# V projected as K is, from its codes, and all rope sine products on GpSimd, in a fused attention and FFN kernel

## The chip, the core and the metric

The kernel runs on one core of a Trainium2 chip. A core has five engines that each work through a queue of their own: TensorE (PE in the rows; PEld is its weight loads) multiplies matrices into PSUM, VectorE (DVE), ScalarE (ACT) and GpSimd (POOL) work elementwise, and SyncE (SP) issues the DMAs. An engine takes its instructions strictly in the order written, and waits on semaphores. The metric is the device time of one execution in microseconds.

## The reference, cut to what matters

```python
GS, BASE = 128, 10000.0                       # NH, NKV, HD = 32, 8, 128; x is (4, 256, 512)
w = (codes - 8) * repeat(scales, GS, axis=0)  # for q, k, v and o
xn = layernorm(x)
q, k, v = xn @ wq, xn @ wk, xn @ wv           # 32 heads of q, 8 of k and v
q, k = rope(q), rope(k)                       # re = xe*cos - xo*sin, ro = xo*cos + xe*sin
scores = q @ k.T * HD ** -0.5 + causal mask   # four heads of q share one of k and v
s = softmax(scores) @ v @ wo
g = silu(gelu(xn @ inter_w + inter_b) @ output_w + output_b)
return x + s * g
```

## The kernel before

All products are made in fp16 with a split: an operand is a high half, its value rounded to fp16, and a low half, the rest. A product of two split operands takes three matmuls (`product`: high by high, high by low, low by high). The 4-bit codes less 8 are exact in fp16, so K and Q are projected from codes with two matmuls per 128 input rows (`project`): the codes against the high and the low half of the normalised input. Their scales differ for each of the four 128-row slices, so each slice goes to a PSUM bank of its own (two banks, `ps_proj`, alternate; `RING` and `FILLS` give the order in which they are filled). ScalarE scales the first slice into `part` (`first_partial`) and VectorE adds the three others (`add_partial`). The result is transposed, head dimension on partitions, 512 tokens in a row.

V is handled otherwise. ScalarE reads its codes, GpSimd multiplies them by the scales (`scale_v`), ScalarE and GpSimd split the weights (`split_hi_v`, `split_lo_v`). `project_v` then multiplies tokens by weights, four tiles of 128 tokens by 128 columns, four slices and three matmuls each, 48 matmuls for half of the tokens, so that V comes out with tokens on partitions. ScalarE and VectorE split it out of PSUM (`v_split_hi`, `v_split_lo`).

Rope turns a finished tile of K or Q (ten a group: K0, Q0 to Q3 for the first two batches, K1, Q4 to Q7 for the others). GpSimd multiplies `part` by the cosines (`rope_cos`), two DMAs swap the halves of the partitions into `rope_sin`, VectorE multiplies that by the sines (`rope_sin_product`), GpSimd adds (`rope_sum`), ScalarE takes the high half (`rot_hi`), GpSimd the low one (`rot_lo`). `part`, `rope_sin` and `rot` have three slots.

The outer loop is over eight groups, one KV head each with its four query heads; a group also does a part of the FFN (`ffn1`, gelu, `ffn2`; its weights are loaded and split in every second group). `scores`, `mask_max`, `exps`, `prob_hi`, `prob_lo`, a DMA transpose of the probabilities, `attend` and `project_o` follow per batch, and the outputs are accumulated in SBUF. The order of each engine is written out by hand as one loop over turns, in which one group's end overlaps the next one's start; calls for groups that don't exist do nothing, and so the first and last groups run in the same order as the others.

## Time and profile before

| what | value |
|---|---|
| median of 3 runs | 718.21 us (717.5 to 719.09) |
| the profiled execution's own time | 721.68 us |
| its span, first to last instruction | 719.8 us |
| busy: TensorE, VectorE, ScalarE, GpSimd | 668.1, 634.6, 504.7, 418.0 us |
| mean granted TensorE clock | 0.995 of full speed |

Busy time is the time in which an engine had an instruction under way; the rest of the span it waited. Matmuls are pipelined and overlap, so a row's length is more than the place it takes. The rows further down come from the profiled execution.

### The profile page before, as it was taken

What the parts mean: (1) busy time and instruction counts of PE and PEld (TensorE: products, weight loads), DVE (VectorE), ACT (ScalarE), POOL (GpSimd) and SP (SyncE); (2) the same over time, 40 slices, a digit from 0 to 9 for tenths busy, and PEclk for the clock granted to TensorE, in tenths of its full rate; (3) what the DMA queues carried; (4) which work ended last, traced back from release to release, by engine and by line L of the source; (5) the groups of instructions that cost most, each with busy time, mean ns of one, the idle gap of its engine ahead of it and who ended that gap; (6) DMA issues with size and microseconds to landing.
All of it is one profiled execution on the core that took longest, in us unless ns stands there. A gap on an engine that the chain in (4) does not pass through costs nothing.

```text
span 719.8 us, 14582 instructions
## 1 busy us (share of the span) xinstructions
PE 668.1 (93%) x4512; PEld 385.7 (54%) x4512; DVE 634.6 (88%) x1518; ACT 504.7 (70%) x1308; POOL 418.0 (58%) x332
## 2 busy tenths in 40 slices
PE   2878999999999899999999999999999999999975
PEld 2263555746466464855456464665547455574632
DVE  5799989798999989788998998879999998879977
ACT  3578596767869497675867678685976858686761
POOL 2695737486375745767274773848368573748500
PEclk9999999999999999999999999999999999999999
DMA  9447634584356733656356842647345762328425
GB/s 328 158 119 197 166 63 94 121 208 100 89 141 161 198 77 80 154 143 144 73 131 157 205 92 64 148 110 195 79 111 143 202 148 60 86 40 210 69 44 140
DMA packets 139276, 94.38 MB, mean 131 GB/s; under 512 B 105920, under 2 KB 106176, under 8 KB 139200
## 3 DMA queue, kind: packets, MB, share of 16 engines
q1 hardware_dynamic: 139056, 93.38, 53.3%
q8 instruction: 38, 0.62, 0.4%
q14 instruction: 38, 0.31, 0.2%
q10 hardware_dynamic: 144, 0.07, 0.0%
HBM read 45.18 MB, written 2.10 MB: 66 GB/s over the span
## 4 chain that ended last, share of the span: by engine, by line
PE 47%; DVE 26%; issue 9%; ACT 8%; POOL 5%; DMA 3%; SPq 1%; POOLq 0%; ACTq 0%; DVEq 0%
DVE part L867 8%; PE ps_proj L1168 6%; PE ps_proj L1169 5%; PE ps_o L1263 5%; PE ps_o L1265 5%; PE ps_o L1264 5%; DVE rope_sin L875 4%; DVE prob L914 3%; PE ps_proj L1149 3%; PE ps_proj L1151 3%; PE ps_proj L1150 3%; POOL rot L439 3%; DVE w_lo L944 2%; ACT prob L634 2%; DMA rope_sin<-part 2%
## 5 line engine op out<-in xcount | busy, mean ns | idle before, releaser
L431 POOL TENSOR_TENSOR rot<-part,const 128x512 f32<-128x512 f32 x80 | 113.0, 1416 | 90.3 <-DVE part L867 90.3
L867 DVE SCALAR_TENSOR_TENSOR part<-ps_proj,q_scale,part 128x512 f32<-128x512 f32 x192 | 143.1, 746 | 13.4 <-PE ps_proj L1169 9.6
L439 POOL TENSOR_TENSOR rot<-rot,rope_sin 128x512 f32<-128x512 f32 x80 | 103.6, 1296 | 46.8 <-DVE rope_sin L875 46.8
L1168 PE MATMUL ps_proj<-xnT_hi,wq_code 128*128 128x512 f16 x256 | 98.2, 384 | 5.8 <-DVE part L867 4.8
L914 DVE SCALAR_TENSOR_TENSOR prob<-ps_s,rowinv,prob 128x128 f16<-128x128 f32 (+1 forms) x256 | 93.4, 410 | 11.0 <-ACT prob L634 10.2
L1263 PE MATMUL ps_o<-wb_hi,aT_hi 128*128 128x512 f16 x256 | 97.9, 382 | 3.3 <-DVE acc L937 1.7
L1169 PE MATMUL ps_proj<-xnT_lo,wq_code 128*128 128x512 f16 x256 | 97.7, 382 | 0.0
L1264 PE MATMUL ps_o<-wb_lo,aT_hi 128*128 128x512 f16 x256 | 97.6, 381 | 0.0
L1265 PE MATMUL ps_o<-wb_hi,aT_lo 128*128 128x512 f16 x256 | 97.5, 381 | 0.0
L607 ACT ACTIVATE qT_hi<-rot 128x512 f16<-128x512 f32 x64 | 40.5, 633 | 68.7 <-POOL rot L439 68.2
L451 POOL TENSOR_TENSOR qT_lo<-rot,qT_hi 128x512 f16<-128x512 f32 x64 | 78.9, 1236 | 14.1 <-ACT qT_hi L607 14.1
L875 DVE TENSOR_TENSOR rope_sin<-rope_sin,const 128x512 f32<-128x512 f32 x80 | 84.1, 1051 | 3.2 <-DMA rope_sin<-part 3.2
L421 POOL TENSOR_TENSOR wb_lo<-b_stage,wb_hi 128x512 f16<-128x512 f32 x32 | 39.3, 1244 | 75.4 <-ACT wb_hi L562 75.4
L593 ACT ACTIVATE part<-ps_proj,q_scale 128x512 f32<-128x512 f32 x64 | 43.8, 685 | 44.1 <-PE ps_proj L1169 43.6
L1149 PE MATMUL ps_proj<-xnT_hi,w_hi 128*128 128x256 f16 x256 | 69.8, 272 | 3.0 <-DVE v_lo L882 3.0
L1151 PE MATMUL ps_proj<-xnT_hi,w_lo 128*128 128x256 f16 x256 | 69.8, 273 | 0.0
L1150 PE MATMUL ps_proj<-xnT_lo,w_hi 128*128 128x256 f16 x256 | 69.8, 273 | 0.0
L621 ACT ACTIVATE ps_s<-ps_s,negmax 128x128 f32<-128x128 f32 x128 | 43.9, 343 | 32.8 <-DVE negmax L894 32.6
L1150 PE MATMUL ps_s<-kT_lo,qT_hi 128*128 128x128 f16 (+1 forms) x256 | 62.9, 246 | 0.0
L1151 PE MATMUL ps_s<-kT_hi,qT_lo 128*128 128x128 f16 (+1 forms) x256 | 62.3, 246 | 0.0
L634 ACT ACTIVATE prob<-ps_s,rowinv 128x256 f16<-128x256 f32 x128 | 61.3, 479 | 0.0
L894 DVE CUSTOM_DVE_ANT_0 ps_s<-ps_s,const 128x256 f32<-128x256 f32 x128 | 59.5, 465 | 0.0
(112 smaller groups left out, 1822.8 us busy)
## 6 DMA issues: line engine op xcount, KB each, us to landing
code_ring<-codes SPq DMA_DIRECT2D x80, 256.0 KB, 3.4
rope_sin<-part SPq DMA_DIRECT2D x160, 128.0 KB, 2.3
scale_buf<-scales SPq DMA_DIRECT2D x40, 256.0 KB, 5.2
w_stage<-w SPq DMA_DIRECT2D x32, 256.0 KB, 3.0
yacc<-x SPq DMA_DIRECT2D x4, 512.0 KB, 5.5
pT<-prob SPq DMA_TRANSPOSE x64, 3.7
scale_buf<-x SPq DMA_DIRECT2D x1, 1024.0 KB, 5.7
b_stage<-x SPq DMA_DIRECT2D x1, 1024.0 KB, 6.1
```

The lines of the kernel that those rows point to most:

```text
L431: nc.gpsimd.tensor_tensor(rot[:, n % SLOTS, :], part[:, n % SLOTS, :], cos_t, ALU.mult).then_inc(cos_done, 1)
L439: nc.gpsimd.tensor_tensor(rot[:, n % SLOTS, :], rot[:, n % SLOTS, :], rope_sin[:, n % SLOTS, :], ALU.add).then_inc(rope_done, 1)
L867: nc.vector.scalar_tensor_tensor(out=part[:, n % SLOTS, :], in0=ps_proj[k % 2][:, :], scalar=scale, in1=part[:, n % SLOTS, :], op0=ALU.mul ...
L875: nc.vector.tensor_tensor(rope_sin[:, n % SLOTS, :], rope_sin[:, n % SLOTS, :], sin_t, ALU.mult).then_inc(sin_done, 1)
L914: last = nc.vector.scalar_tensor_tensor(out=prob16[:, p, 1, i, c], in0=ps_s[h][:, c], scalar=rowinv[:, h, st:st + 1], in1=prob16[:, p, 0, ...
L1150: nc.tensor.matmul(out, lh, rl, start=False, stop=False)
L1151: last = nc.tensor.matmul(out, ll, rh, start=False, stop=stop and k == n - 1)
L1168: nc.tensor.matmul(ps_proj[k % 2][:, :], w, xnT_hi[:, k, tokens], start=True, stop=False)
L1169: nc.tensor.matmul(ps_proj[k % 2][:, :], w, xnT_lo[:, k, tokens], start=False, stop=True).then_inc(fill_done, 1)
L1263: nc.tensor.matmul(ps_o[:, :], aT_hi[:, b % 2, h, q], wb_hi[:, h, :], start=h == 0, stop=False)
L1264: nc.tensor.matmul(ps_o[:, :], aT_hi[:, b % 2, h, q], wb_lo[:, h, :], start=False, stop=False)
L1265: last = nc.tensor.matmul(ps_o[:, :], aT_lo[:, b % 2, h, q], wb_hi[:, h, :], start=False, stop=h == HPG - 1)
```

## The change

**V.** Its codes become `wv_code` in one ScalarE read; the steps that scaled and split the weights on ScalarE and GpSimd are gone, and so are the loads of V's scales as rows (they come once, as columns, `v_scale`). `project_v` works as `project` does: per slice two matmuls with 512 columns into alternating banks, 8 per half. ScalarE scales the first slice into `vT` (one buffer), VectorE adds three (`v_add_partial`), ScalarE splits off the high half and GpSimd the low one, and a DMA transposes both (128 x 1024, 16-bit) into `v16`, which `attend` waits for. **Sines.** All ten sine products of a group are GpSimd's. **Order.** All engines' orders are new: groups 0 and 7 have orders of their own, and between them the loop runs in another order than before. V's halves now stand between projections of Q.

```diff
-SCALED = ["V", "B0", "B1", "B2", "B3"]
+SCALED = ["B0", "B1", "B2", "B3"]
-FILLS = ["K0", "Q0", "Q1", "Q2", "Q3", "V0", "V1", "F0", "K1", "Q4", "Q5", "Q6", "Q7", "F1"]
+FILLS = ["K0", "Q0", "Q1", "V0", "Q2", "Q3", "F0", "K1", "Q4", "Q5", "V1", "Q6", "Q7", "F1"]
+SINES_ON_POOL = ["K0", "Q0", "Q1", "Q2", "Q3", "K1", "Q4", "Q5", "Q6", "Q7"]
...
+            def transpose_v(g, m):
+                if not exists(g):
+                    return
+                sp.wait_ge(v_lo_done, 2 * g + m + 1)
+                after(sp, pv_done, 2 * unit(g - 1, 2 * m + 1) + 2)
+                sp.dma_start_transpose(v16[:, m, :, :, :].rearrange("p s t n -> p (s t) n"),
+                                       vT16[:, m, :, :].rearrange("p s n -> p (s n)")).then_inc(v_landed[m], 16)
...
+            def v_split_lo(g, m):
+                if not exists(g):
+                    return
+                pool.wait_ge(v_hi_done, 2 * g + m + 1)
+                nc.gpsimd.tensor_tensor(vT16[:, m, 1, :], vT[:, :], vT16[:, m, 0, :], ALU.subtract
+                                        ).then_inc(v_lo_done, 1)
...
+            def rope_sin_product(g, name):
+                if not exists(g):
+                    return
+                n = tile(g, name)
+                pool.wait_ge(swap_landed[n % SLOTS], 32 * (n // SLOTS) + 32)
+                nc.gpsimd.tensor_tensor(rope_sin[:, n % SLOTS, :], rope_sin[:, n % SLOTS, :], sin_t, ALU.mult
+                                        ).then_inc(sin_done[1], 1)
...
+            def v_first_partial(g, m):
+                if not exists(g):
+                    return
+                act.wait_ge(v_filled, 4 * (2 * g + m) + 1)
+                after(act, v_lo_done, 2 * g + m)
+                nc.scalar.activation(vT[:, :], ps_proj[0][:, :], ACT.Copy, scale=v_scale[:, KT_D * g:KT_D * g + 1]
+                                     ).then_inc(v_first_read, 1)
+
+            def v_split_hi(g, m):
+                if not exists(g):
+                    return
+                act.wait_ge(v_added, 3 * (2 * g + m) + 3)
+                after(act, v_landed[m], 16 * g)
+                nc.scalar.activation(vT16[:, m, 0, :], vT[:, :], ACT.Copy).then_inc(v_hi_done, 1)
...
+            def v_add_partial(g, m, k):
+                if not exists(g):
+                    return
+                dve.wait_ge(v_filled, 4 * (2 * g + m) + k + 1)
+                if k == 1:
+                    dve.wait_ge(v_first_read, 2 * g + m + 1)
+                else:
+                    dve.wait_ge(v_added, 3 * (2 * g + m) + k - 1)
+                nc.vector.scalar_tensor_tensor(out=vT[:, :], in0=ps_proj[k % 2][:, :],
+                                               scalar=v_scale[:, KT_D * g + k:KT_D * g + k + 1], in1=vT[:, :],
+                                               op0=ALU.mult, op1=ALU.add).then_inc(v_added, 1)
...
-                last.then_inc(v_done, 1)
...
+            def project_v(g, m, k):
+                if not exists(g):
+                    return
+                bank_free(pe, g, f"V{m}", k)
+                pe.wait_ge(v_read, g + 1)
...
+                w, tokens = wv_code[:, P * k:P * k + P], slice(512 * m, 512 * m + 512)
+                nc.tensor.matmul(ps_proj[k % 2][:, :], w, xnT_hi[:, k, tokens], start=True, stop=False)
+                nc.tensor.matmul(ps_proj[k % 2][:, :], w, xnT_lo[:, k, tokens], start=False, stop=True
+                                 ).then_inc(v_filled, 1)
...
-                pe.wait_ge(v_lo_done, 2 * g + b // 2 + 1)
+                pe.wait_ge(v_landed[b // 2], 16 * g + 16)
```

Three places of the new order, without waits. The first is the start of TensorE's program, where `ps_s` and `ps_pv` rows are transposes of the input and `wk_code` rows the first K tile. Before:

```order
L1277 MATMUL ps_s<-const,acc 128x128 x16
L1277 MATMUL ps_pv<-const,acc 128x128 x4
L1277 MATMUL ps_o<-const,acc 128x128 x4
L1168 MATMUL ps_proj<-xnT_hi,wk_code 128x512
L1169 MATMUL ps_proj<-xnT_lo,wk_code 128x512
```

Now:

```order
L2376 MATMUL ps_s<-const,acc 128x128 x16
L2271 MATMUL ps_proj<-xnT_hi,wk_code 128x512
L2272 MATMUL ps_proj<-xnT_lo,wk_code 128x512
...
L2376 MATMUL ps_pv<-const,acc 128x128 x4
L2271 MATMUL ps_proj<-xnT_hi,wq_code 128x512
```

The K tile moved ahead of the transposes of the fifth and sixth token tiles, which now stand behind it and behind two Q tiles.

The second is GpSimd in the middle of a group, from K1's cosine product on (`part` by `const` is a cosine, `rope_sin` by `const` a sine, `rot` by `rope_sin` the sum). Before:

```order
L431 TENSOR_TENSOR rot<-part,const 128x512 x2
L439 TENSOR_TENSOR rot<-rot,rope_sin 128x512
L431 TENSOR_TENSOR rot<-part,const 128x512
L451 TENSOR_TENSOR kT_lo<-rot,kT_hi 128x512
L439 TENSOR_TENSOR rot<-rot,rope_sin 128x512
```

Now:

```order
L582 TENSOR_TENSOR rot<-part,const 128x512
L572 TENSOR_TENSOR wb_lo<-b_stage,wb_hi 128x512
L589 TENSOR_TENSOR rope_sin<-rope_sin,const 128x512
L598 TENSOR_TENSOR rot<-rot,rope_sin 128x512
L582 TENSOR_TENSOR rot<-part,const 128x512
L610 TENSOR_TENSOR kT_lo<-rot,kT_hi 128x512
L589 TENSOR_TENSOR rope_sin<-rope_sin,const 128x512
L598 TENSOR_TENSOR rot<-rot,rope_sin 128x512
```

The sine stands between a tile's cosine and its sum, and one split of the output weights came between too.

The third is GpSimd at the end of Q7 in the same group (`vT` is the low half of V's second half, `b_stage` the next group's output weights). Before:

```order
L439 TENSOR_TENSOR rot<-rot,rope_sin 128x512
L451 TENSOR_TENSOR qT_lo<-rot,qT_hi 128x512
L399 TENSOR_TENSOR v_stage<-v_stage,scale_buf 128x512
L431 TENSOR_TENSOR rot<-part,const 128x512
L406 TENSOR_TENSOR wv_lo<-v_stage,wv_hi 128x512
```

Now:

```order
L589 TENSOR_TENSOR rope_sin<-rope_sin,const 128x512
L598 TENSOR_TENSOR rot<-rot,rope_sin 128x512
L610 TENSOR_TENSOR qT_lo<-rot,qT_hi 128x512
L557 TENSOR_TENSOR vT<-vT 128x512
L565 TENSOR_TENSOR b_stage<-b_stage,scale_buf 128x512
L582 TENSOR_TENSOR rot<-part,const 128x512
```

The weights' scaling and split are gone; the split of V itself stands behind Q7's, one row ahead of the next group's work.

## Rows read from the trace of the kernel before

**Rows 1.** The page: busy us (share) xinstructions, and TensorE's tenths in 40 slices.

```profile
PE 668.1 (93%) x4512; PEld 385.7 (54%) x4512; DVE 634.6 (88%) x1518; ACT 504.7 (70%) x1308; POOL 418.0 (58%) x332
...
PE   2878999999999899999999999999999999999975
```

**Rows 2.** Windows: stretch, us, busy us (count) of PE, PEld, DVE, ACT, POOL, clock, DMA.

```profile
0.00:19.40 19.40, 5.42 (x25) 4.95 (x26) 10.60 (x34) 6.76 (x12) 5.83 (x12) 1.00 0.91 334
19.40:48.40 29.00, 22.20 (x158) 10.70 (x157) 25.79 (x39) 17.19 (x35) 21.11 (x16) 0.94 0.43 125
48.40:98.40 50.00, 44.83 (x298) 26.45 (x299) 45.51 (x114) 37.60 (x100) 32.82 (x27) 1.00 0.62 156
98.40:179.90 81.50, 81.12 (x563) 47.86 (x561) 70.30 (x178) 59.56 (x159) 50.76 (x40) 1.00 0.54 124
179.90:265.70 85.80, 82.21 (x563) 47.08 (x561) 81.15 (x186) 63.38 (x167) 52.01 (x40) 1.00 0.56 136
...
515.60:601.50 85.90, 82.28 (x563) 47.24 (x562) 81.45 (x186) 63.47 (x167) 52.02 (x40) 1.00 0.55 136
601.50:680.00 78.50, 78.20 (x544) 46.15 (x542) 68.58 (x169) 55.84 (x151) 49.95 (x39) 1.00 0.45 99
680.00:719.80 39.80, 27.87 (x133) 12.30 (x131) 30.80 (x71) 18.10 (x48) 0.00 (x0) 0.96 0.37 88
```

**Rows 3.** The timeline of PE, two places: start us, us, what.

```profile
206.13 0.22 PE L1149 MATMUL ps_proj<-wv_hi,xnT_hi 128*128 128x128 f16 x1 [0.69 <-DVE part L867]
...
208.81 0.22 PE L1149 MATMUL ps_s<-kT_hi,qT_hi 128*128 128x128 f16 x1
...
301.79 0.38 PE L1263 MATMUL ps_o<-wb_hi,aT_hi 128*128 128x512 f16 x1
...
302.87 0.38 PE L1265 MATMUL ps_o<-wb_hi,aT_lo 128*128 128x512 f16 x1
```

**Rows 4.** Groups by line and shape: busy us, mean ns | idle before.

```profile
L867 DVE SCALAR_TENSOR_TENSOR part<-ps_proj,q_scale,part 128x512 f32<-128x512 f32 x192 | 143.1, 746 | 13.4 <-PE ps_proj L1169 9.6 <-ACT part L593 0.3
...
L875 DVE TENSOR_TENSOR rope_sin<-rope_sin,const 128x512 f32<-128x512 f32 x80 | 84.1, 1051 | 3.2 <-DMA rope_sin<-part 3.2
...
L621 ACT ACT_TABLE_LOAD x17 | 21.8, 1283 | 0.3
...
L882 DVE SCALAR_TENSOR_TENSOR v_lo<-ps_proj,v_hi 128x512 f16<-128x512 f32 x16 | 10.9, 684 | 4.9 <-ACT v_hi L614 4.9
```

**Rows 5.** By tile rope_sin: ns min/median/max, first and last start; landing in us.

```profile
L295 SPq DMA_DIRECT2D rope_sin<-part x80: 461/467/1108, 24.0 to 669.7; - x80
L296 SPq DMA_DIRECT2D rope_sin<-part x80: 477/597/1363, 24.6 to 670.2; - x80
L875 DVE TENSOR_TENSOR rope_sin<-rope_sin,const x80: 673/1090/1559, 28.1 to 672.9; 128x512 f32<-128x512 f32 x80
L439 POOL TENSOR_TENSOR rot<-rot,rope_sin x80: 1262/1271/1725, 29.8 to 674.5; 128x512 f32<-128x512 f32 x80
...
DMA to landing us min/median/max: 2.2/2.3/6.8
```

**Rows 6.** The timeline of DVE, then of POOL, same microseconds.

```profile
124.22 0.69 DVE L875 TENSOR_TENSOR rope_sin<-rope_sin,const 128x512 f32<-128x512 f32 x1
...
123.15 1.17 POOL L451 TENSOR_TENSOR qT_lo<-rot,qT_hi 128x512 f16<-128x512 f32 x1
124.27 1.77 POOL L431 TENSOR_TENSOR rot<-part,const 128x512 f32<-128x512 f32 x1
```

**Rows 7.** The timeline of DVE, then of PE twice, first group.

```profile
14.86 0.69 DVE L850 SCALAR_TENSOR_TENSOR xnT_lo<-ps_s,xnT_hi 128x512 f16<-128x512 f32 x1 [0.16 <-ACT xnT_hi L680]
...
19.39 0.63 PE L1168 MATMUL ps_proj<-xnT_hi,wk_code 128*128 128x512 f16 x1
...
48.35 0.27 PE L1149 MATMUL ps_proj<-xnT_hi,w_hi 128*128 128x256 f16 x1 [2.15 <-DVE v_lo L882]
```

**Rows 8.** The page's DMA issues: median us to landing.

```profile
pT<-prob SPq DMA_TRANSPOSE x64, 3.7
```

More of the change, by code:

```diff
@@ new lines, in _ @@
+            swap(7, "Q4")
+            swap(7, "Q5")
+            transpose_prob(7, 1, 0)
+            transpose_prob(7, 1, 1)
+            swap(7, "Q6")
+            swap(7, "Q7")
+            load_x_again(7, 1)
+            transpose_prob(7, 2, 0)
+            transpose_v(7, 1)
+            transpose_prob(7, 2, 1)
+            transpose_prob(7, 3, 0)
+            transpose_prob(7, 3, 1)
+            store(7, 0)
+            store(7, 1)
+            store(7, 2)
+            store(7, 3)
+            store(7, 4)
@@ L389, in _ @@
+            store(7, 5)
+            store(7, 6)
+            store(7, 7)
             sp.wait_ge(out_landed, 16 * TT)
@@ L791, in _ @@
[L791 to L804 removed]
+                read_b(turn, 2)
@@ new lines, in _ @@
+            project_v(0, 1, 2)
+            project_v(0, 1, 3)
+            ffn2(0, 0, 0, 0)
+            project(0, "Q6", 0)
+            project(0, "Q6", 1)
+            attend(0, 1, 0)
+            project(0, "Q6", 2)
+            project(0, "Q6", 3)
+            ffn2(0, 0, 0, 1)
+            project(0, "Q7", 0)
+            scores(0, 2, 0)
+            project(0, "Q7", 1)
+            project(0, "Q7", 2)
+            scores(0, 2, 1)
+            ffn2(0, 0, 1, 0)
+            project(0, "Q7", 3)
@@ new lines, in _ @@
+            project_v(1, 0, 0)
+            project_o(0, 2, 1, 1)
+            project_v(1, 0, 1)
+            project_v(1, 0, 2)
+            project_v(1, 0, 3)
+            ffn2(0, 1, 0, 0)
+            project(1, "Q2", 0)
+            project(1, "Q2", 1)
+            attend(0, 3, 0)
+            project(1, "Q2", 2)
+            project(1, "Q2", 3)
+            ffn2(0, 1, 0, 1)
+            project(1, "Q3", 0)
+            project(1, "Q3", 1)
+            scores(1, 0, 0)
+            project(1, "Q3", 2)
@@ new lines, in _ @@
+            project_o(6, 0, 1, 1)
+            project_v(6, 1, 1)
+            project_v(6, 1, 2)
+            ffn2(6, 0, 0, 0)
+            project_v(6, 1, 3)
+            project(6, "Q6", 0)
+            ffn2(6, 0, 0, 1)
+            project(6, "Q6", 1)
+            scores(6, 2, 0)
+            project(6, "Q6", 2)
+            project(6, "Q6", 3)
+            ffn2(6, 0, 1, 0)
+            project(6, "Q7", 0)
+            project(6, "Q7", 1)
+            attend(6, 1, 0)
+            project(6, "Q7", 2)
```

2118 lines of the change are left out of this document (1696 added, 422 removed).

## The prediction

> **What bounds the kernel now.** I read the page first. TensorE is busy 668.1 of 719.8 us, VectorE 634.6, ScalarE 504.7, GpSimd 418.0, and TensorE's slices stand at 9, with one 8, from the fifth to the third from the end [rows 1]. So TensorE comes first and VectorE right behind it. An average hides stages, so I cut the span into stretches, each but the first and the last two from one group's K0 projection to the next, the first group cut again at its first FFN product [rows 2]. The reader should see three kinds. In one kind of group (98.4 to 179.9, and two more, from 265.7 and from 434.3) TensorE is busy 81.1 of 81.5 us: little but its own work sets the time. In the other kind (179.9 to 265.7, the last of three from 515.6), where both FFN weights are split, VectorE is busy 81.2 of 85.8 us and TensorE loses 3.6: there VectorE's queue sets the pace. At the two ends TensorE idles: 14.0 us before the first projection, 6.8 and 5.2 in the first group, 11.9 in the last 39.8.
>
> **TensorE.** What a matmul costs is the distance from its start to the next start, not its row's length, since rows overlap. Half a group's V takes 48 matmuls with 128 columns, from 206.13 to the scores at 208.81: 2.68 us [rows 3]. The new `project_v` does the half in eight with 512 columns; five such of the output projection take 301.79 to 302.87, so 0.216 each [rows 3], and eight 1.73 us. Saved: 0.95 a half, 1.9 a group, **15.2 us** over 16 halves. This lies on the path wherever TensorE has no idle time.
>
> **VectorE.** It loses 80 sine products, 84.1 us, and 16 V splits of 684 ns, 10.9 us. It gains 48 scaled adds out of PSUM like those of Q, at 746 ns: 35.8 us [rows 4]. Net -59.2 us, 7.4 a group. A group with weight splits falls from 81.2 to 73.8 us, clearly below TensorE's 79 to 80, so the 3.6 us lost there should mostly go.
>
> **GpSimd.** The two products per group that made V's weights become two V splits, form for form, so they cancel. The ten sines per group are new on this engine; it has not done that product, but the sum has the same shape and operands of the same kinds: 1.27 us median, 1.73 at most [rows 5]. I take 1.27, since the excess over it comes from VectorE: a sine starts on VectorE at 124.22 and lasts 0.69, and the GpSimd product beside it, started at 124.27, lasts 1.77, half a us over its usual length [rows 6]. Gone from VectorE, the sine can't do that. So GpSimd goes from 50.8 to 63.5 us a group, 68.1 at the high bound, inside TensorE's 79. What counts is the order: from the first K1 matmul to the last of Q7 the new program holds 99 matmuls with 512 columns, 21 with 256 and 12 with 128, which I put at 0.216, 0.108 (half of it) and 0.056 (2.68/48): 24.4 us. The five tiles need 3 x 1.27 + 1.17 (a split beside no two-input operation of VectorE) [rows 6] = 5.0 us each on GpSimd, 24.9. GpSimd thus keeps step with TensorE but has no slack there; it catches up in the 6.7 us without projections that follow. Each sine also waits for its swap: 2.3 us to land [rows 5], of which the cosine ahead of it covers 1.27. I charge **+3 us** for scores that come late (bounds 0 to 8, one us a group).
>
> Against this move speaks the Trainium skill, Perfetto Trace Analysis, Optimizing Scalar/DVE Operations: the two engines share an SBUF port, so shifting work between them might not help. The trace agrees that they collide: the sine on VectorE ranges from 673 to 1559 ns [rows 5]. By that rule VectorE's relief would be lost, and the time would be that of the first rival below; by the trace most of the collision leaves with the sine, as 64 two-input operations out of SBUF (weight and FFN splits) remain of 144.
>
> **ScalarE and queues.** The order of ScalarE has 14 more table loads (34 before, 48 now), at 1283 ns [rows 4] 18 us, and eight more copies, each shorter than such a load: at most 28 us, 3.5 a group on 59.6 to 63.4 [rows 2], hidden below 79; without that cover it would be the 28. The sync queue loses eight scale loads and gains 16 transposes of V, two thirds as large as those of the probabilities, which land in 3.7 us [rows 8]. The second half's transpose is the tight one: on GpSimd its split stands behind Q7's, so 1.17 + 3.7 = 4.9 us must pass between Q7's split and the attention of batch 2. The new TensorE order has 5.4 us there (three scores, one FFN1 piece, two output halves, at the prices above). I charge nothing; bounds 0 and a second transpose ahead of it, 3.7 - 0.5 = 3.2 a group.
>
> **First and last group.** The first K0 matmul was at 19.39, behind eight further transposes of x; it needs the last `xnT_lo` of the first four, done at 14.86 + 0.69 = 15.55 [rows 7]. In the new order it stands ahead of those transposes: up to 3.8 us. The first FFN product started at 48.35 after a wait for VectorE [rows 7]; the second V half, formerly ahead of it, is moved behind. Against this, GpSimd must now do two rope tiles' sines before the first scores. I take **-5 us** (bounds 0, and 10, which is 3.8 and most of the 6.8 idle). For the tail **-2** of the 11.9 idle (bounds 0 and 5): the chain from softmax over transpose, attention and output to the store stays.
>
> **The sum**, on the profiled span of 719.8: three plain groups and the piece from 601.5 to 680, 4 x 1.9 = -7.6. Three groups with weight splits: floor 81.5 - 1.9 = 79.6, ceiling 85.8 - 1.9 = 83.9; I take 80.6 (nearest the plain groups, with one us of waits), -5.2 each, -15.6. First group -1.9 - 5. Tail -2. GpSimd +3. Together -29.1: 690.7. That execution's own time is 721.7, 1.9 over its span, and 3.5 over the median of the runs, 718.2; so 690.7 + 1.9 - 3.5 = **689**. With all low bounds: -7.6 - 18.6 - 11.9 - 5 = -43, 675. With the high ones but for the two late-work rivals: -15.2 + 8 = -7, 711.
>
> **Rivals.**
> *VectorE gets no relief*. If each of the 64 remaining splits waits for a whole GpSimd product more, 1.27 us, that is 81 us, more than the 59 set free. Then only the matmuls' 15.2 count: 718.2 - 15.2 = 703. For it: the 0.5 us of [rows 6]. Against: the PSUM operations, most of VectorE's work, stay at 746 and 684 ns with GpSimd running. Chance 0.12.
> *V arrives late.* 3.2 us a group at batch 2's attention: 689 + 26 = 715, about 705 if only half the groups show it. For: the sync queue is in order. Against: 0.5 us in hand. 0.08.
> *GpSimd sets the pace*, the slow side. Place: sine, sum and split of each tile in one in-order queue. If each tile exposes its swap (2.3 less 1.27, and 1.06 for the two issues, 467 and 597 ns in rows 5) and ScalarE's copy (about 0.7), that is 2.8 x 10 on 63.5: 91.5 a group against 83.7 now (the mean of 81.5 and 85.8); seven times 7.8 on 718, less the 7 of the two ends, 766. It decides from 2.0 us per tile on, where 63.5 + 20 reaches 83.7; just past it the time is 725 to 740. For: no slack in the dense stretch. Against: the cosines of the next tile stand between. 0.08.
> *Better than forecast*, ends at their low bounds, under 680: 0.10.
>
> **How the numbers follow.** The forecast, 680 to 700, has 0.58; the remaining 0.04 is cancelling into no change. A measurement of this kernel can tell about 0.2%. Faster 0.88, same 0.04, slower 0.08. The range 676 to 711 leaves out the slow side, part of the late V and the very best.
>
> **What would show it.** Right: TensorE's matmuls 640 fewer; groups of 79 to 81 us of one kind only, TensorE idle under 2 in each; VectorE near 575 and GpSimd near 520 us in all, sums and sines at 1.27; first K0 matmul near 15.6. Wrong: TensorE waiting for `qT_lo` or for V's transpose before batch 2 in every group; hT and weight splits on VectorE near 2 us; GpSimd without idle time; the first FFN product not before 46.

## The result and the profile after

The changed kernel takes 709.55 us (median, 707.6 to 710.26), the kernel before 718.65 beside it; the ratio is 0.9869, 95% interval 0.9842 to 0.9895. So it is faster by 1.3%, where 4% were forecast: 709.55 lies within the stated range, just under its upper end, and of the 29 us forecast 9.1 came.

The profiled execution has a span of 707.6 us, 12.2 less than that of before. The page's first rows, which answer to [rows 1]:

```profile
PE 657.8 (93%) x3872; PEld 348.8 (49%) x3872; DVE 581.0 (82%) x1470; ACT 531.6 (75%) x1330; POOL 515.2 (73%) x412
...
PE   2778999999999999999998999999999999999886
```

The 640 matmuls are gone and VectorE and GpSimd stand near the loads foreseen (575 and 520). The stretches, as in [rows 2], cut again at each group's first K0 matmul (columns: start and end, us, busy us of PE, PEld, DVE, ACT, POOL with counts, clock, DMA share and rate):

```profile
15.70:92.10 76.40, 63.84 (x353) 32.70 (x354) 60.29 (x137) 56.35 (x132) 67.46 (x54) 0.93 0.66 169
92.10:170.20 78.10, 76.81 (x463) 41.35 (x462) 62.73 (x167) 58.13 (x154) 58.28 (x48) 1.00 0.52 127
170.20:253.60 83.40, 80.95 (x483) 42.55 (x482) 72.49 (x181) 67.61 (x170) 65.11 (x51) 1.00 0.57 140
253.60:334.80 81.20, 80.41 (x483) 42.89 (x481) 64.69 (x172) 62.67 (x160) 61.55 (x51) 1.00 0.56 130
334.80:419.50 84.70, 81.14 (x480) 42.57 (x480) 71.81 (x180) 67.72 (x169) 65.34 (x51) 1.00 0.60 138
...
501.00:584.90 83.90, 81.10 (x482) 42.64 (x480) 72.33 (x181) 68.00 (x171) 65.62 (x51) 1.00 0.60 139
```

There are still two kinds of group. A plain one takes 81.2 us, where 81.5 less the saved 1.9 would be 79.6; one with weight splits takes 83.4, 84.7 or 83.9, 2.0 to 2.4 less than before, hardly more than the matmuls saved. (The stretch from 92.1 is shorter because 18 matmuls were moved out of it, as told further down.) VectorE fell from 81 to 72 us in the groups with weight splits, and TensorE still idles 2.5 to 3.6 us in them. What ends TensorE's idle time now and before, grouped by line (after the second bar: idle us just ahead of these matmuls and what ended it; the page and the view of lines). Before:

```profile
L1149 PE MATMUL ps_s<-kT_hi,qT_hi 128*128 128x128 f16 (+1 forms) x256 | 56.6, 247 | 2.1 <-POOL qT_lo L451 0.9
L1212 PE MATMUL ps_o<-w_hi,hT_hi 128*128 128x512 f16 x128 | 48.7, 380 | 6.3 <-DVE acc L937 4.2 <-DVE acc L934 1.4 <-DVE yacc L976 0.8
L1149 PE MATMUL ps_proj<-xnT_hi,w_hi 128*128 128x256 f16 x256 | 69.8, 272 | 3.0 <-DVE v_lo L882 3.0
```

After:

```profile
L2252 PE MATMUL ps_s<-kT_hi,qT_hi 128*128 128x128 f16 (+1 forms) x256 | 57.0, 248 | 11.8 <-POOL qT_lo L610 10.7 <-DVE prob L1600 0.2
L2311 PE MATMUL ps_o<-w_hi,hT_hi 128*128 128x512 f16 x128 | 48.7, 380 | 0.4 <-DVE acc L1623 0.4
L2252 PE MATMUL ps_proj<-xnT_hi,w_hi 128*128 128x256 f16 x256 | 70.6, 276 | 2.4 <-DVE w_lo L1630 2.4
L2283 PE MATMUL ps_proj<-xnT_hi,wv_code 128*128 128x512 f16 x64 | 24.4, 381 | 2.9 <-DVE vT L1570 1.7 <-DVE part L1559 0.9
L2344 PE MATMUL ps_pv<-pT,v 128*128 128x512 f16 x64 | 24.3, 379 | 4.1 <-DMA v<-vT 1.6 <-issue 1.0 <-DMA pT<-prob 0.9
```

The FFN output's waits for VectorE's accumulations went, as forecast (6.3 to 0.4); over all its matmuls TensorE's waits for VectorE fell from 20.9 to 14.7 us. In their place the scores wait for the low half of Q from GpSimd: 10.7 us where it was 0.9. The page's chain of the work that ended last shows the same exchange, as shares of the span; before, then after:

```profile
PE 47%; DVE 26%; issue 9%; ACT 8%; POOL 5%; DMA 3%; SPq 1%; POOLq 0%; ACTq 0%; DVEq 0%
```

```profile
PE 48%; POOL 18%; DVE 13%; issue 7%; ACT 7%; DMA 6%; SPq 1%; POOLq 0%; DVEq 0%; ACTq 0%
```

The sine itself is as short as foreseen; its tile's view (ns min/median/max, first and last start) gives

```profile
L589 POOL TENSOR_TENSOR rope_sin<-rope_sin,const x80: 1260/1272/1799, 25.2 to 665.7; 128x512 f32<-128x512 f32 x80
```

but GpSimd's stretch of five rope tiles is not. Its timeline in a group with weight splits, first and last rows of K0 to Q3 (start, us, what, and idle time ahead with what ended it):

```profile
183.85 1.27 POOL L582 TENSOR_TENSOR rot<-part,const 128x512 f32<-128x512 f32 x1 [7.80 <-DVE part L1559]
186.72 1.28 POOL L589 TENSOR_TENSOR rope_sin<-rope_sin,const 128x512 f32<-128x512 f32 x1 [1.60 <-DMA rope_sin<-part]
...
192.11 1.17 POOL L610 TENSOR_TENSOR kT_lo<-rot,kT_hi 128x512 f16<-128x512 f32 x1 [1.21 <-ACT kT_hi L927]
...
206.92 1.72 POOL L582 TENSOR_TENSOR rot<-part,const 128x512 f32<-128x512 f32 x1
...
212.99 2.72 POOL L610 TENSOR_TENSOR qT_lo<-rot,qT_hi 128x512 f16<-128x512 f32 x2
215.67 1.15 POOL L557 TENSOR_TENSOR vT<-vT 128x512 f16<-128x512 f32 x1
```

From 183.85 to 215.71 (212.99 + 2.72) are 31.9 us, against the 24.9 that I had put for five tiles. The difference is a scaling product that stands among them (1.28), waits for the swap and for ScalarE's high half (1.60 and 1.21 above), and rows that run 1.7 us, most of them beside VectorE's weight splits. The stretch that the forecast named, from K1's cosine to Q7's low half, took 30.0 us in this group (227.04 to 257.07). Behind the last low half comes V's split. TensorE waits twice at the end of this stretch:

```profile
214.65 0.23 PE L2252 MATMUL ps_s<-kT_hi,qT_hi 128*128 128x128 f16 x1 [0.41 <-POOL qT_lo L610]
...
215.77 0.23 PE L2252 MATMUL ps_s<-kT_hi,qT_hi 128*128 128x128 f16 x1 [0.45 <-POOL qT_lo L610]
```

### The profile page after: what moved, and what is told of

It is laid out like the page before. It is cut to its first block, busy times and chain, and to the rows that moved or that the text cites. A ratio compares the mean times of both kernels' runs of the same rounds, so it can differ in the third digit from the quotient of the medians.

```text
span 707.6 us, 13475 instructions
## 1 busy us (share of the span) xinstructions
PE 657.8 (93%) x3872; PEld 348.8 (49%) x3872; DVE 581.0 (82%) x1470; ACT 531.6 (75%) x1330; POOL 515.2 (73%) x412
## 4 chain that ended last, share of the span: by engine, by line
PE 48%; POOL 18%; DVE 13%; issue 7%; ACT 7%; DMA 6%; SPq 1%; POOLq 0%; DVEq 0%; ACTq 0%
PE ps_proj L2271 7%; PE ps_proj L2272 6%; POOL rope_sin L589 5%; DMA rope_sin<-part 4%; POOL rot L598 4%; PE ps_o L2362 4%; DVE part L1559 4%; PE ps_o L2364 4%; PE ps_o L2363 4%; POOL qT_lo L610 4%; POOL rot L582 3%; PE ps_s L2252 2%; DVE prob L1600 2%; PE ps_s L2254 2%; PE ps_s L2253 2%
## 5 line engine op out<-in xcount | busy, mean ns | idle before, releaser
L582 POOL TENSOR_TENSOR rot<-part,const 128x512 f32<-128x512 f32 x80 | 109.4, 1368 | 61.1 <-DVE part L1559 61.1
L589 POOL TENSOR_TENSOR rope_sin<-rope_sin,const 128x512 f32<-128x512 f32 x80 | 106.0, 1326 | 24.0 <-DMA rope_sin<-part 23.7
L1600 DVE SCALAR_TENSOR_TENSOR prob<-ps_s,rowinv,prob 128x128 f16<-128x128 f32 (+1 forms) x256 | 91.9, 410 | 19.9 <-ACT prob L961 19.7
L610 POOL TENSOR_TENSOR qT_lo<-rot,qT_hi 128x512 f16<-128x512 f32 x64 | 77.4, 1215 | 13.3 <-ACT qT_hi L927 13.3
L2252 PE MATMUL ps_s<-kT_hi,qT_hi 128*128 128x128 f16 (+1 forms) x256 | 57.0, 248 | 11.8 <-POOL qT_lo L610 10.7
L572 POOL TENSOR_TENSOR wb_lo<-b_stage,wb_hi 128x512 f16<-128x512 f32 x32 | 39.9, 1259 | 29.1 <-ACT wb_hi L882 29.1
```

Of the source, the lines that this page charges most:

```text
L582: nc.gpsimd.tensor_tensor(rot[:, n % SLOTS, :], part[:, n % SLOTS, :], cos_t, ALU.mult).then_inc(cos_done, 1)
L589: nc.gpsimd.tensor_tensor(rope_sin[:, n % SLOTS, :], rope_sin[:, n % SLOTS, :], sin_t, ALU.mult).then_inc(sin_done[1], 1)
L2252: nc.tensor.matmul(out, lh, rh, start=start and k == 0, stop=False)
```

## The experiments

Every run is told by its median and by its ratio to the kernel before, which ran beside it (717.5 to 719.3 us); the changed kernel's ratio is 0.9869. Theory A was the prediction's: VectorE's relief pays, GpSimd costs little. Theory B: GpSimd's in-order queue takes the relief back. Others arose on the way.

**The sines alone, in the old order.** The sine function moves from VectorE to GpSimd, ahead of each sum:

```diff
+                rope_sin_product(turn - 4, "Q4")
                 rope_sum(turn - 4, "Q4")
...
-                rope_sin_product(turn - 7, "Q4")
```

> The kernel before with one part of the change alone: all ten sine products of a group on GpSimd, each just ahead of its sum; V and the order of everything else as before. Theory A (VectorE's relief is worth what it was charged, and the new order loses it): the three groups with weight splits fall from about 86 to 82 or 83 us, in all 706 to 711. Theory B (GpSimd's in-order chain of cosine, sine, sum and split takes the relief back in the form of scores that wait for the low half of Q): the waits on VectorE fall, those on GpSimd rise as much or more, 716 to 726.

Measured: 751.53 us, ratio 1.0475 (1.0461 to 1.0489). The rows of the scores:

```profile
L1149 PE MATMUL ps_s<-kT_hi,qT_hi 128*128 128x128 f16 (+1 forms) x256 | 57.0, 248 | 37.5 <-POOL qT_lo L459 37.4
```

Alone, this part of the change costs 34 us, beyond even what theory B had given: the scores' waits for GpSimd rise from 0.9 to 37.4 us. The rival in which GpSimd sets the pace is what happens in the old order. The changed kernel keeps most of it away; its order does that, or its order together with the new V, which these runs don't separate.

**The sines back on VectorE, in the new order.** The engine is now chosen by one function; VectorE's calls stand behind the last scaled add of the next tile:

```diff
+def on_vector(g, name):
+    return True
...
                 add_partial(turn - 1, "Q4", 3)
+                rope_sin_product(turn - 1, "K1")
```

> The changed kernel with all sine products back on VectorE, each placed behind the last scaled add of the tile after it; GpSimd's order is the same without them. V by codes and the new order stay. Theory B says that GpSimd was the cost: TensorE's waits for the low half of Q shrink from about 14 us to 5, VectorE's busy time rises to about 655, and the time is 700 to 710. Theory A (the relief of VectorE is needed): VectorE at 655 us of work paces groups with splits at 87 or more, 720 to 735.

Measured: 743.53 us, ratio 1.0369 (1.0353 to 1.0385). VectorE is busy 635.9 us, about as in the kernel before, and yet the kernel is 26 us slower than that one, and slower than either theory had given. Where it loses most:

```profile
L2327 PE MATMUL ps_proj<-xnT_hi,wq_code 128*128 128x512 f16 x256 | 98.7, 386 | 18.2 <-DVE part L1557 15.2 <-ACT part L911 1.1 <-DVE vT L1576 0.9
```

The projections wait for scaled adds that stand behind a sine in VectorE's queue. VectorE itself stands idle 7.1 us ahead of the sines, mostly for the swap. So VectorE's relief is real and large in this order, 34 us against the sines at this place in its queue, and my theory B was wrong about this run; that a split between both engines is better is not yet excluded.

**No sines at all, and the first group's alone.** In the first kernel the product is narrowed:

```diff
-                nc.gpsimd.tensor_tensor(rope_sin[:, n % SLOTS, :], rope_sin[:, n % SLOTS, :], sin_t, ALU.mult
+                nc.gpsimd.tensor_tensor(rope_sin[:, n % SLOTS, 0:8], rope_sin[:, n % SLOTS, 0:8], sin_t[:, 0:8], ALU.mult
```

> The changed kernel, but the sine product on GpSimd covers 8 of its 512 columns; the other 504 are left out, the swap, the waits and the sum stay. It takes the sines off both engines and so bounds what their place can be worth. Theory B: GpSimd's busy time falls by about 95 us, waits for the low half of Q nearly go, plain groups 79 us, 692 to 699. Theory C (the new order's own waits, V's adds and the weight splits, hold the time, GpSimd hardly): 703 to 708.

Measured: 697.65 us, ratio 0.973 (0.9712 to 0.9749); the scores wait 3.9 us for the low half of Q instead of 10.7. The sines on GpSimd cost 709.55 - 697.65 = 11.9 us by the medians, and some 10 by the two ratios. I had charged 3. The groups with weight splits fall to 82.1 us on average, while plain ones stay at 81.1 and 80.3.

In the second kernel the first group's sines go to VectorE:

```diff
+def on_vector(g, name):
+    return g == 0
```

> The changed kernel with the ten sine products of the first group alone on VectorE. If GpSimd's sines are what delays the first scores (they start near 38.7 us and the next wait until 40.3), these start 2 to 3 us earlier, the second group's K0 comes 3 to 5 us earlier, and the time is 704 to 707. If VectorE's scaled adds pace the first group anyway, the time stays within 1 us of the changed kernel, or rises by up to 5.

Measured: 712.15 us, ratio 0.9925 (0.9913 to 0.9938), 2.6 us slower. The first group gains nothing by it: the next group's K0 comes at 93.0 instead of 92.1. The expected 704 to 707 did not come; the other branch, a rise of up to 5, did.

**One product less in the dense stretch; V's adds; two sines on VectorE.** The three edits:

```diff
                 rope_cos(turn, "K0")
+                scale_b(turn, 1)
                 rope_sin_product(turn, "K0")
...
-                scale_b(turn - 1, 1)
```

```diff
-                nc.vector.scalar_tensor_tensor(out=vT[:, :], in0=ps_proj[k % 2][:, :],
+                nc.vector.scalar_tensor_tensor(out=vT[:, 0:8], in0=ps_proj[k % 2][:, 0:8],
```

```diff
+def on_vector(g, name):
+    return name in ("Q1", "Q5")
```

> The changed kernel with one GpSimd product moved: the scaling of the second part of the output weights goes from behind Q0's sum, in the middle of the stretch of five rope tiles, to between the cosine and the sine of K0, where GpSimd waits 1.6 us for the swap. Groups 1 to 6. If the number of products that GpSimd must finish before the scores is what holds TensorE there (theory B), the low halves of Q2 and Q3 are ready up to 1.3 us earlier and the time falls by 3 to 7 us, to 703 to 707. If something else ends that wait (theory C), nothing moves by more than 1 us.

> The changed kernel, but the 48 scaled adds of V on VectorE cover 8 of 512 columns; the other 504 are left out, all waits stay. It bounds what the new load on VectorE costs. Theory B (GpSimd's chain holds the time): VectorE's busy time falls by about 32 us and the time only by 1 to 4, to 706 to 709. Theory C (V's adds on VectorE are the other half of the missing gain): 8 us or more, below 702.

> The changed kernel with two of the ten sine products of each group, those of Q1 and Q5, on VectorE, behind V's third scaled add; GpSimd has one product less in each of its two dense stretches. Theory B: waits for the low half of Q shrink by 4 to 8 us in all; VectorE has room for 16 products in the plain groups, hardly in those with weight splits; 702 to 708. If VectorE has no room at that place at all: 711 to 716.

Measured: 707.79 us (0.9854, 0.9839 to 0.9869), 709.28 (0.9865, 0.9844 to 0.9885) and 728.53 (1.0134, 1.0117 to 1.0152). The moved scaling brings nothing that the intervals can tell, so one product less ahead of the last tile is not enough. With V's adds gone, VectorE's busy time falls to 554.3 us and the time does not move: the scores then wait 15.2 us for the low half of Q instead of 10.7. V's adds are thus covered as long as GpSimd is late. Two sines of ten on VectorE cost 19 us, more than either expectation: 16 products of about 1.04 us, and VectorE's queue stands still 5.9 us ahead of them, nearly all for the swap. The row of this kernel that shows it:

```profile
L2327 PE MATMUL ps_proj<-xnT_hi,wq_code 128*128 128x512 f16 x256 | 98.8, 386 | 22.7 <-DVE part L1557 19.5 <-DVE vT L1576 1.3 <-ACT part L911 1.1
```

**V alone, in the old order.** Sines and order as before; the eight fills of V in two rows of four behind Q3, two buffers:

```diff
-                project_v(turn, 0)
+                project_v(turn, 0, 0)
+                project_v(turn, 0, 1)
                 scores(turn, 0, 1)
...
-                v_split_lo(turn - 7, 0)
+                v_add_partial(turn - 7, 0, 1)
+                v_add_partial(turn - 7, 0, 2)
+                v_add_partial(turn - 7, 0, 3)
```

> The kernel before with one part of the change alone: V by its codes, with the scaled adds on VectorE, two buffers for it, both halves where they stood before (behind Q3), their transposes ahead of the first two transposes of the probabilities; the sine products stay on VectorE, the order is the old one. TensorE loses 15 us of matmuls. If VectorE has slack for 25 us more: 703 to 712. If VectorE was the bound in the groups with splits and V's adds come on top of the sines: 725 to 745.

Measured: 766.39 us, ratio 1.0671 (1.0652 to 1.069). That is beyond both expectations, and its own row says why it can't stand for V as such: TensorE waits 25.8 us for ScalarE's first read of V, which stands too far back in ScalarE's list in my order.

```profile
L1209 PE MATMUL ps_proj<-xnT_hi,wv_code 128*128 128x512 f16 x64 | 30.8, 481 | 40.5 <-ACT vT L629 25.8 <-DVE vT L909 7.7 <-DVE part L890 6.9
```

What this run shows is that V by its codes can cost 48 us at such a place; what V alone would bring at a good one stays open.

**The last tile, or all the others.** Two complementary cuts of the sine (theory L: latency of the last tile; theory B: GpSimd's load):

```diff
+                cols = slice(0, 8 if name in ("Q3", "Q7") else 512)
...
+                cols = slice(0, 8 if name not in ("Q3", "Q7") else 512)
```

> The changed kernel, but the sine products of Q3 and Q7 alone, the last tile ahead of each set of scores, cover 8 of 512 columns; the other 504 are left out. Theory L (latency: what ends TensorE's waits is the chain of the last tile, from its last scaled add over swap, sine, sum and high half to its low half, some 8 to 9 us, which a sine on GpSimd makes longer): two of ten sines give back more than half of the 12 us that all ten gave, 701 to 704. Theory B (occupancy: the number of products that GpSimd must finish in the stretch): two of ten give a fifth, 706 to 708.

> The counterpart: the sine products of the other eight tiles of a group cover 8 of 512 columns, those of Q3 and Q7 are whole. Theory L: the last tile's chain keeps its length when GpSimd is otherwise free, so little is gained, 705 to 709. Theory B: four fifths of the 12 us, 699 to 702.

Measured: 700.7 us (0.9751, 0.972 to 0.9781) without two sines of ten, 705.72 (0.9823, 0.9796 to 0.985) without the other eight. By stretches, changed kernel, then the first, then the second of these (first group; the six groups after it):

```profile
15.70:92.10 76.40, 63.84 (x353) 32.70 (x354) 60.29 (x137) 56.35 (x132) 67.46 (x54) 0.93 0.66 169
92.10:584.90 492.80, 480.62 (x2863) 254.98 (x2862) 410.09 (x1051) 388.14 (x980) 378.36 (x299) 1.00 0.57 134
```

```profile
15.40:93.00 77.60, 64.88 (x352) 33.28 (x353) 59.98 (x137) 55.94 (x132) 64.92 (x55) 0.91 0.66 166
93.00:579.50 486.50, 479.48 (x2864) 255.27 (x2863) 413.66 (x1051) 386.45 (x981) 366.92 (x298) 1.00 0.57 136
```

```profile
15.50:88.70 73.20, 61.77 (x352) 31.91 (x353) 57.01 (x136) 55.67 (x131) 57.17 (x54) 0.95 0.68 175
88.70:578.90 490.20, 481.08 (x2863) 254.97 (x2862) 405.74 (x1051) 386.69 (x982) 327.57 (x299) 1.00 0.57 135
```

In the six groups the last tile's sine is worth 492.8 - 486.5 = 6.3 us, the other eight together 2.6. These are single executions: with the first group's sines on VectorE, the six groups run the changed kernel's own order and took 495.7, so 2.9 us can come from nothing, and the 2.6 are not shown. In the first group it is the other way: 3.2 us by the eight, nothing by the last. The clock differs there (0.93, 0.95 and 0.91), but without all sines and V's adds the stretch took 73.4 us at 0.93 too, so it is not the clock alone. In the six groups, then, the last tile counts far more than the number of products that GpSimd has done before.

**What is late next.** Sines and V's adds both narrowed, with the edits shown above.

> The changed kernel with all sine products and all scaled adds of V covering 8 of 512 columns; the rest is left out. It asks what is late next, when neither GpSimd's sines nor VectorE's new adds hold anything. If these two are the whole of the missing gain, the groups come to 79 or 80 us and the time to 687 to 692. If something else (the first group, the tail, the weight splits) holds the rest, 694 to 698.

Measured: 692.78 us, ratio 0.9653 (0.9627 to 0.9679), between the two expectations. With the sines out of the way V's adds do cost something: 697.65 - 692.78 = 4.9 us, which they did not with the sines there. The groups come to 482.9 us for six, 80.5 each.

**Scores later on TensorE.** Two FFN pieces go ahead of the waiting scores:

```diff
+                ffn1(turn, 0, 1, 0)
                 scores(turn, 0, 2)
...
+                ffn1(turn - 1, 1, 1, 1)
                 scores(turn - 1, 2, 3)
```

> The changed kernel with two pieces of the FFN's first product moved on TensorE, from behind the scores that wait for the low half of Q to ahead of them (12 matmuls of 256 columns each, 1.3 us; groups 1 to 6). All work stays. Theory L: the waits of the last tile's scores, 0.4 to 1.2 us a place, are covered by this work, 3 to 6 us in all, 703 to 707. If the later scores make softmax and its transposes late instead, the time stays or rises to 712.

Measured: 716.78 us, ratio 0.9981 (0.9964 to 0.9998): the change's gain is nearly all gone, more than either expectation allowed. The row of the scores:

```profile
L2252 PE MATMUL ps_s<-kT_hi,qT_hi 128*128 128x128 f16 (+1 forms) x256 | 57.2, 248 | 15.1 <-DVE prob L1600 9.0 <-POOL qT_lo L610 5.5
```

The wait for GpSimd is halved as planned, but the next batch's scores now wait 9.0 us for the probabilities to be read out of their bank. At this place the scores can't be later; that leaves an earlier low half of Q.

**The last tile in halves.** Sine, sum, high and low half of Q3 and Q7 for the tokens of the two batches apart; all work is kept:

```diff
-                rope_sin_product(turn - 1, "Q3")
-                rope_sum(turn - 1, "Q3")
+                sin_half(turn - 1, "Q3", 0)
+                sum_half(turn - 1, "Q3", 0)
                 rot_lo(turn - 1, "Q2")
-                rot_lo(turn - 1, "Q3")
+                lo_half(turn - 1, "Q3", 0)
+                sin_half(turn - 1, "Q3", 1)
+                sum_half(turn - 1, "Q3", 1)
                 v_split_lo(turn - 1, 0)
+                lo_half(turn - 1, "Q3", 1)
```

> The changed kernel with all work kept: the sine, sum, high and low half of Q3 and Q7 are done in two halves of 256 columns each, and the scores of the fourth head in the first batch of the two wait for the first half alone, which is all that they read. GpSimd's and ScalarE's work in columns is the same, with 6 more GpSimd instructions a group and 2 more of ScalarE. Theory L: the last tile's chain to its first use gets about 2 us shorter, as with two sines left out, and the waits for the low half of Q fall from about 14 us to 6 or less: 699 to 704. If what helped there was fewer columns on GpSimd and not the shorter chain (theory B): 708 to 712.

> The same with the scaling of the second part of the output weights moved ahead of K0's sine as well. Theory L expects the two to add up: 1 to 3 us below the kernel with halves alone, 697 to 702. If they cover the same wait: the same time as with halves alone, within 1 us.

Measured: 705.7 us, ratio 0.9812 (0.9787 to 0.9837), the fastest kernel here that does all the work, just clear of the changed kernel's interval, and between the ranges of the two theories; with the moved scaling 706.45 (0.9828, 0.9809 to 0.9847), no better. The waits:

```profile
L2334 PE MATMUL ps_s<-kT_hi,qT_hi 128*128 128x128 f16 (+1 forms) x256 | 57.1, 248 | 8.4 <-POOL qT_lo L615 4.5 <-DVE prob L1682 3.2
```

The wait for Q falls to 4.5 us, exactly as without the two sines, yet the time falls by 4 instead of 9 us. So an earlier first use shortens that wait, but it isn't all. The six groups took 491.6 us, 1.2 less than in the changed kernel.

**What stands behind the last tile.** First, two sines left out, and a spare product on constants put behind each of the two low halves; second, the halves with the second one ahead of V's split:

```diff
                 rot_lo(turn - 1, "Q3")
+                spare_product(turn - 1, "Q3")
                 v_split_lo(turn - 1, 0)
```

```diff
                 sum_half(turn - 1, "Q3", 1)
-                v_split_lo(turn - 1, 0)
                 lo_half(turn - 1, "Q3", 1)
+                v_split_lo(turn - 1, 0)
```

> The kernel without the sines of Q3 and Q7 (504 of 512 columns left out), to which a spare GpSimd product of 512 columns on constants is added behind each of the two low halves. GpSimd has all its columns again, and the last tile's chain stays as short as without the sine. Theory L (latency of the last tile): the time stays at that of the kernel without these two sines, 699 to 703. Theory B (GpSimd's columns, with what they cost VectorE by collisions): it returns to 706 to 710.

> The kernel with Q3 and Q7 in halves, but the second half's low part ahead of V's split on GpSimd and its high part two steps behind the first on ScalarE. If the lateness of the second half (its low part came 2 us later than in the changed kernel) is what took back half of the gain, the time falls to 700 to 703. If ScalarE now waits for the second sum and holds up softmax behind it, or the second half held nothing: 705 to 709.

Measured: 708.42 us (0.9846, 0.9827 to 0.9866) and 720.99 (1.002, 0.9999 to 1.0042). The spare product takes back 7.7 of the 9 us although it stands behind the last low half; that is theory B's number. Putting the second half ahead of V's split costs 15 us against the halves alone, where a gain or no change was expected. The row of the attention's first matmuls, in the run with the spare product and in the one with the second half ahead of V's split:

```profile
L2361 PE MATMUL ps_pv<-pT,v 128*128 128x512 f16 x64 | 24.5, 383 | 7.3 <-DMA v<-vT 3.5 <-issue 3.2
```

```profile
L2429 PE MATMUL ps_pv<-pT,v 128*128 128x512 f16 x64 | 24.5, 383 | 13.3 <-DMA v<-vT 11.6 <-issue 1.3
```

Behind the low half stands V's split, and behind that V's transpose: a second use at the end of GpSimd's stretch. The waits for it are 11.6 us in the latter run, 2.5 with the halves alone; 3.5 with the spare product, 1.5 without. Theory L, which looked at the last tile alone, falls. Theory B, which counts GpSimd's columns, gives the spare product's time but not that eight sines in the six groups bring so little. I was left with a third, theory T: GpSimd's queue ends in two things for which TensorE is waiting. It doesn't account for all of the 7.7 us, as the attention's waits rose by 3.3 and the scores' by 1.7.

**V's split first.** It goes ahead of the last tile's sine, without and with the halves:

```diff
+                v_split_lo(turn - 1, 0)
                 rope_sin_product(turn - 1, "Q3")
...
-                v_split_lo(turn - 1, 0)
```

> The changed kernel with V's split on GpSimd moved from behind the low half of the last tile (Q3 for the first half, Q7 for the second) to ahead of that tile's sine, where GpSimd waits up to 0.6 us for the swap. All work stays. Theory T (two things hang on the end of GpSimd's stretch, the scores on the last low half and the attention on V's transpose behind it): V lands some 5 us earlier, but the last tile comes up to 0.7 us later, and the two cancel within 3 us, 707 to 713. If V's transpose alone were late: 700 to 706.

> The same with the last tile in halves, so that V is early and the first half of the last tile is early too. Theory T: with both served, the loss of GpSimd's queue goes as far as it did without these two sines, 698 to 703. If something else took back the gain of the halves: 704 to 709.

Measured: 727.29 us (1.0105, 1.0088 to 1.0122) and 712.83 (0.9924, 0.9906 to 0.9942). Both are outside theory T's ranges (707 to 713, 698 to 703). In the first group my edit puts V's second half later than it was there, and that group takes 7.5 and 5.3 us longer; without that the times would still be outside. The six groups after it tell the rest:

```profile
15.40:99.30 83.90, 65.28 (x352) 32.87 (x353) 59.97 (x137) 56.98 (x132) 68.39 (x55) 0.90 0.58 154
99.30:602.20 502.90, 482.80 (x2864) 256.01 (x2863) 409.57 (x1050) 386.89 (x981) 375.14 (x298) 1.00 0.56 131
```

```profile
97.30:587.00 489.70, 479.48 (x2863) 255.69 (x2862) 407.34 (x1050) 388.16 (x993) 383.28 (x331) 1.00 0.58 135
```

One split of 1.2 to 1.7 us more ahead of the last tile costs 502.9 - 492.8 = 10.1 us in twelve stretches, 0.8 each, and the scores' wait for Q rises from 10.7 to 20.9 us: the expected cancelling did not come, and the attention's waits did not shrink (9.1 us where it was 4.1, 7.7 of them without a releaser that the profile shows). With the halves the six groups take 489.7 us, short of the 486.5 without the two sines; the 3.1 less than the changed kernel and 1.9 less than the halves alone are about what single executions differ by. So it is shown that what is late ahead of the last low half lengthens TensorE's wait and the time; how much hangs on V's split stays open. How far a complete kernel could come with a better place in the first group was not tried.

## Why the prediction missed

The step that failed is the charge for GpSimd, +3 us, and with it the 3.3 us a group (5.2 with V's matmuls) that VectorE's relief was to give in the groups with weight splits: the wait moved from VectorE to GpSimd's low half of Q. Two smaller terms failed too, V's adds, put at nothing on the path, and the first group. Term by term:

**TensorE's 15.2 us** came as work: there are 640 matmuls fewer, and the two V matmuls of a slice start 0.22 us apart, as the output projection's do. Since the span fell by 12.2, everything else grew by 3.0, where I had forecast that it would shrink by 29.1 - 15.2 = 13.9. Not all of this stands in the rows as idle time. TensorE's busy time fell by 10.3 us and the rest of its span by 1.9, so some 4.9 of the 15.2 (an estimate from these numbers) went into gaps between starts that overlapping rows hide, or into the lower clock of the first group (0.93, 0.98 before). Plain groups, at a clock of 1.00, lost most of the saving: 81.2 and 81.5 us against 81.3 to 81.8 before, and still 80.9 and 81.0 without sines and V's adds. What opens these gaps no run here shows.

**GpSimd's +3 us** is the term that was most undersized: 11.9 by the run without sines. The reasoning ahead of it ("keeps step with TensorE but has no slack there") was half right: there is no slack, but with 30 to 32 us for the five tiles GpSimd doesn't keep step with the 24.4 that I had put for TensorE. The rival in which GpSimd sets the pace is what the sines alone gave in the old order (751.53). The price was wrong in two ways. I counted the five tiles by durations, 24.9 us, and left the waits inside a tile's chain out, of which the swap's is one row above; they took 31.9. And I charged a mean lateness per group, where the scores behind the last low half have no slack: one split more ahead of it cost 0.8 us a place. The attention behind V's split is a second consumer. I had priced it (0.5 us in hand) and called it covered; in the changed kernel it is, with 1.6 us of waits for V's transpose, but an order that delays V's split meets it (11.6 us).

**The groups with weight splits** were to lose 5.2 us each; the three lost 2.0 to 2.4, and of that 1.9 is V's matmuls. The cause that I named, VectorE's queue, eased: the waits for its accumulations are 0.4 of 6.3 us. In its place came the waits for Q. Without the sines such a group takes about 82 us, and without V's adds too about 81, where 80.6 were forecast.

**The first group's -5** came at its start and was lost again. K0 starts at 15.65, as worked out, and the first FFN product starts at 40.78 instead of 48.35, well before the 46 I had named:

```profile
15.65 0.38 PE L2271 MATMUL ps_proj<-xnT_hi,wk_code 128*128 128x512 f16 x1 [1.56 <-DVE xnT_lo L1542]
...
38.71 0.23 PE L2252 MATMUL ps_s<-kT_hi,qT_hi 128*128 128x128 f16 x1 [1.01 <-POOL qT_lo L610]
...
40.78 0.27 PE L2252 MATMUL ps_proj<-xnT_hi,w_hi 128*128 128x256 f16 x1
```

but from there to the next group's K0 it is 51.3 us (92.1 - 40.78), against 50.1 before, although the new order has 30 matmuls fewer of kinds other than V's ahead of that point. These and 18 from the next group come in the tail instead. At the prices of the prediction (an estimate) that is 3.7 us out of the first group and 2.6 out of the next; so of the 6.3 us by which the next K0 comes earlier, 2.6 are gained, of 6.9 forecast with V's matmuls. GpSimd is busy 67.5 of 76.4 us from K0 on. Without sines that stretch takes 72.9.

**The tail's -2** came to nothing that I can show: the last stretch is 4.4 us longer (118.3 before, 122.7 after). The moved work is 6.3 us by the same estimate, which leaves 1.9 gained, no more than V's matmuls give.

**The offset of 3.5 us** between the profiled execution of before and the median was to stay. The profiled execution of after took 709.47 us, its median is 709.55: nothing of it stayed. Why that one execution of before took longer than the others no run shows; to take its excess off a second time, behind savings that were read from it, was a choice without a reason.

In sum: of 709.55 - 689 = 20.5 us, 9 are GpSimd's (11.9 less 3), 4.9 V's adds, which show once the sines are gone and which I had put at nothing on the path, and 3.5 the offset; 3 remain without a cause that a run has shown, 5 if the sines are priced by the ratios. By place, with the moved matmuls put back, the profiled executions gave 2.6 of 6.9 us in the first group, 7.7 of 21.3 in the six groups after it, and 1.9 of 3.9 in the tail. Most of the miss thus lies in the six groups; there the sines left out give 6.9 more and V's adds left out 3.0, so that some 3.7 stay unexplained. That the time lies within the range is luck: its upper end stood for the matmuls' gain alone with GpSimd 8 us late, but VectorE's queue did ease, and GpSimd cost more.

**VectorE's net -59 us** is nearly right in size (634.6 to 581.0, so -53.6), and the rival that denied it any relief is refuted. Its condition did not come: the 64 remaining weight and FFN splits took 69.8 us where they took 67.9, and putting the sines back costs 34. The Trainium skill, Perfetto Trace Analysis, Optimizing Scalar/DVE Operations, warns that offloading between these two engines might not help since they share a port. Here it helped by 34 us in the changed kernel and hurt by 34 in the old order, and in neither did VectorE's operations grow by that much: the 64 splits took 66.6 us in the old order with the sines on GpSimd. Where they do collide, the trace shows it as the Trainium skill, SBUF — State Buffer, Who interferes with whom, has it: a VectorE operation with two inputs in SBUF is held up beside GpSimd, one with a single such input is not. The 192 scaled adds of Q, with one input in PSUM, range from 735 to 753 ns in the changed kernel, the 16 weight splits of one kind (`w_lo`, L1630), with both inputs in SBUF, from 682 to 1736. Two of them, the add beside a low half on GpSimd (204.57 to 205.73), the split beside a sine from 205.69 and a cosine from 206.92:

```profile
205.10 0.75 DVE L1559 SCALAR_TENSOR_TENSOR part<-ps_proj,q_scale,part 128x512 f32<-128x512 f32 x1
205.77 1.73 DVE L1630 SCALAR_TENSOR_TENSOR w_lo<-w_stage,w_hi 128x512 f16<-128x512 f32 x1
```

**ScalarE's 14 table loads and V's transposes on the sync queue** cost nothing visible, as foreseen: ScalarE's share of the chain that ended last is 7%, 8% before, GpSimd's low halves of Q wait 13.3 us for its high halves, 14.1 before, and TensorE waits 1.6 us in all for V.

## What to carry to other kernels

Price an engine that works a chain in order by what stands at its end: ask which consumers hang on its last two or three results, and count the waits inside the chain (a swap, another engine's half), not only the durations. The same move cost 34 us in one kernel's order and paid 34 in the other's, so a move and the order around it are one change and can't be costed apart. When the stall that was aimed at disappears and the time stays, look at the consumer next to it: here the wait went from VectorE's accumulations to the low half of Q, and, when that was shortened, to V's transpose and to the softmax behind.

## What the runs showed that I had not expected

The granted clock was 0.93 in the first group of the changed kernel and 0.90 to 1.00 in the same stretch of the others (1.00 without sines, 0.90 where V's split came early). In the changed kernel it stood at 0.50, the lower of its two levels (1.2 and 2.4 GHz), from 42 to 44 us, for instance. From 30 to 40 us TensorE had been busy 5.70 us there, and 5.58 without the sines, where the clock stayed at 1.00; so idle time alone doesn't explain the fall, and what it costs is not shown. And moving 1.3 us of matmuls ahead of a wait of 0.4 to 0.5 us did not hide it but lost 7 us: the scores then waited 9.0 us for their bank to be read.
